# Layer 2 of a fused four-layer cross-attention kernel: the sums of softmax weights as products with ones

**Profiler page.** One profiled execution on the slowest core, in us unless ns is written; L12 is line 12 of the kernel. 1 busy time (PEld: TensorE's weight loads), 2 busy tenths in 40 slices (PEclk: granted clock), 3 DMA queues, 4 the chain that ended last, 5 costly groups with the idle time before them and its releaser, 6 DMA issues.

```text
span 404.3 us, 8673 instructions; the slowest of 8 cores (403.0 to 404.3 us)
## 1 busy us (share of the span) xinstructions
PE 395.2 (98%) x3173; PEld 338.2 (84%) x3173; DVE 275.6 (68%) x605; ACT 245.3 (61%) x594; POOL 93.7 (23%) x137
## 2 busy tenths in 40 slices
PE   7999999999999999999999999999999999999996
PEld 7788898988998889888898988978866987767695
DVE  3668678776777667687686754673695676698522
ACT  4466566566577475566656563862685765699510
POOL 0612154441435041361431433000000400100000
PEclk9999999999999999999999999999999999999999
DMA  7999998755442203952624252299750499900000
GB/s 173 204 303 227 224 311 242 245 171 198 140 173 106 105 2 119 305 202 107 208 89 172 105 208 106 46 315 315 255 194 4 128 300 269 311 2 3 0 3 23
DMA packets 15381, 66.84 MB, mean 165 GB/s; under 512 B 1430, under 2 KB 2678, under 8 KB 9068
## 3 DMA queue, kind: packets, MB, share of 16 engines
q1 hardware_dynamic: 15070, 65.93, 52.5%
q10 hardware_dynamic: 270, 0.37, 0.5%
HBM read 66.04 MB, written 0.25 MB: 164 GB/s over the span
## 4 chain that ended last, share of the span: by engine, by line
PE 88%; DVE 6%; DMA 3%; ACT 1%; issue 1%; SPq 0%; ACTq 0%
PE bank_proj L304 13%; PE bank_proj L306 13%; PE bank_proj L305 13%; PE bank_o L821 5%; PE bank_o L313 4%; PE bank_x L304 4%; PE bank_s L313 4%; PE bank_x L305 4%; PE bank_x L306 4%; PE bank_t L808 2%; PE bank_o L975 2%; PE bank_proj L934 2%; PE bank_s L951 2%; PE bank_t L951 2%; DVE piece_low L1428 2%; DMA raw<-in_ctxT 1%
## 5 line engine op out<-in xcount | busy, mean ns | idle before, releaser
L1428 DVE TENSOR_TENSOR piece_low<-raw,piece_high 128x512 fp32r<-128x512 f32 x123 | 84.5, 720 | 5.3 <-ACT piece_high L1140 4.0
L1140 ACT CAST piece_high<-raw 128x512 fp32r<-128x512 f32 x123 | 71.9, 620 | 4.9 <-DMA raw<-in_block 4.2
L1869 POOL TENSOR_SCALAR p<-p,rinv 112x376 f32<-112x376 f32 x32 | 39.3, 1228 | 146.1 <-DVE rinv L1556 146.1
L304 PE MATMUL bank_proj<-ctxT_high,piece_high 128*128 128x376 f32 (+1 forms) x140 | 47.7, 341 | 0.7 <-DVE ctxT_low L1562 0.7
L306 PE MATMUL bank_proj<-ctxT_high,piece_low 128*128 128x376 f32 (+1 forms) x140 | 47.1, 336 | 0.0
L305 PE MATMUL bank_proj<-ctxT_low,piece_high 128*128 128x376 f32 (+1 forms) x140 | 47.1, 336 | 0.0
L304 PE MATMUL bank_proj<-vblock_high,ctxT_high 128*126 128x512 f32 x108 | 43.2, 400 | 1.0 <-DVE vblock_low L1428 0.8
L306 PE MATMUL bank_proj<-vblock_high,ctxT_low 128*126 128x512 f32 x108 | 42.6, 395 | 0.0
L305 PE MATMUL bank_proj<-vblock_low,ctxT_high 128*126 128x512 f32 x108 | 42.5, 393 | 0.0
L1428 DVE TENSOR_TENSOR vblock_low<-raw,vblock_high 128x512 fp32r<-128x512 f32 x39 | 31.7, 823 | 13.9 <-ACT vblock_high L1140 13.9
L1222 ACT ACTIVATE p<-bank_s,nmx 112x376 f32<-112x376 f32 x32 | 18.4, 576 | 33.5 <-DVE nmx L1549 33.5
(11 more groups left out here) (268 smaller groups left out, 907.7 us busy)
## 6 DMA issues: line engine op xcount, KB each, us to landing
raw<-in_block SPq DMA_DIRECT2D x32, 1024.0 KB, 7.3
raw<-in_qw SPq DMA_DIRECT2D x7, 1024.0 KB, 7.9
raw<-in_m0up SPq DMA_DIRECT2D x4, 1024.0 KB, 6.0
raw<-in_m1up SPq DMA_DIRECT2D x4, 1024.0 KB, 8.2
raw<-in_block SPq DMA_DIRECT2D x8, 256.0 KB, 5.0
row<-in_rows SPq DMA_DIRECT2D x8, 224.0 KB, 11.6
raw<-in_qw SPq DMA_DIRECT2D x4, 256.0 KB, 4.6
raw<-in_l1q SPq DMA_DIRECT2D x1, 1024.0 KB, 10.2
```

The source lines that it names most:

```text
L304: pe.matmul(out, sh, mh, start=first, stop=False)
L1140: nc.scalar.copy(split_piece(u)[0], raw_piece(u)).then_inc(w_high, 1)
L1428: nc.vector.tensor_tensor(low, raw_piece(u), high, ALU.subtract).then_inc(w_split, 1)
L1869: nc.gpsimd.tensor_scalar(p[:, n % 2, 0:SKB], p[:, n % 2, 0:SKB], rinv[:, n % 2:n % 2 + 1], None, ALU.mult).then_inc(p_normed, 1)
```

**Old kernel.**

| what | value |
|---|---|
| time, median of 3 runs | 406.29 us (406.23 to 406.3) |
| the profiled execution's own time | 406.06 us |
| its span, slowest core | 404.3 us |
| PE busy | 395.2 us (98%) |
| DVE busy | 275.6 us (68%) |
| ACT busy | 245.3 us (61%) |
| granted TensorE clock | 1.0 |

**Reference program.**

```
q = (hidden_state @ Wq + bq).reshape(b, l, KVH, GROUPS, HD).transpose(0, 2, 3, 1, 4)
k = (encoder_hidden_state @ Wk + bk).reshape(b, s, KVH, HD).transpose(0, 2, 1, 3)
v = (encoder_hidden_state @ Wv + bv).reshape(b, s, KVH, HD).transpose(0, 2, 1, 3)
scores = jnp.einsum('bkgld,bksd->bkgls', q, k) * scale + encoder_attention_mask[:, :, None, :, :]
attn = jax.nn.softmax(scores, axis=-1)
out = jnp.einsum('bkgls,bksd->bkgld', attn, v).transpose(0, 3, 1, 2, 4).reshape(b, l, H)
x = out @ Wo + bo + hidden_state        # then a layer norm with gamma and beta
```

**Modification.** For layer 2 alone, the exponential no longer writes the sum of the weights. Instead each group's weighing is followed by 12 products of the same shape, whose stationary operand is a block of 32 columns, 16 of ones and 16 of zeros (which half depends on whether the group is even or odd), so that the sums arrive in PSUM on the partitions and in the layout of the weighed values. VectorE takes the reciprocal of that 128x112 block and multiplies. The spreading of the reciprocals, their turn and ScalarE's copy of it fall away in layer 2. In groups 1, 3 and 5 ScalarE copies out three of the four turned heads and VectorE one; the last group keeps its split of two and two. GpSimd fills the ones and zeros once. ScalarE's order of exponentials and copies is written anew to place the third copy.

```diff
@@ class Attention
+        self.summed = layer == "2"
         self.turns = []
         for k in range(groups + 2):
-            if self.ends(k - 2) is not None:
+            if self.ends(k - 2) is not None and not self.summed:
                 self.turns.append(("R", self.ends(k - 2)))
...
         heads = range(HG * group, HG * (group + 1))
-        return heads[1::2] if group == self.groups - 1 else heads[:HG // 2]
+        more = self.summed and group % 2 == 1
+        return heads[1::2] if group == self.groups - 1 else heads[:HG // 2 + more]
...
+        weighted = lambda at: slice(2 * (at % 2) * SQ, (2 * (at % 2) + 1) * SQ)
+        summed = lambda at: slice((2 * (at % 2) + 1) * SQ, 2 * (at % 2 + 1) * SQ)
...
@@ TensorE
+                def weigh_summed(a, i, values_of):
+
+                    s, at = small[a.layer], a.chunk(i)
+                    first, last = i % a.per == 0, i % a.per == a.per - 1
+                    for t in range(a.tiles):
+                        for r in range(HG):
+                            pe.matmul(obank[band(r), weighted(at)], values_of(i, t, r),
+                                      pts[0:KW, (HG * i + r) % PSLOTS, t, :], start=(t == 0 and first), stop=False)
+                    for t in range(a.tiles):
+                        for r in range(HG):
+                            mm = pe.matmul(obank[band(r), summed(at)], ones[:, i % 2, :],
+                                           pts[0:KW, (HG * i + r) % PSLOTS, t, :], start=False,
+                                           stop=(t == a.tiles - 1 and last))
+                    mm.then_inc(s["pv_done"], 1)
...
                     elif a.layer == "2" and i == 0:
                         pe.wait_ge(v3_out, 1)
+                        pe.wait_ge(ones_made, 1)
+                    if a.summed:
+                        weigh_summed(a, i, values_of)
+                        return
...
-                        if a.ends(k - 2) is not None:
+                        if a.ends(k - 2) is not None and not a.summed:
                             turn_scales(a, a.ends(k - 2))
...
@@ ScalarE
+                    accumulate = {} if a.summed else {"accum_out": sums[:, n:n + 1]}
                     nc.scalar.activation(ps[:, n % PSLOTS, 0:a.keys], ps[:, n % PSLOTS, 0:a.keys], ACT.Exp, scale=-1.0,
-                                         bias=nms[:, n % PSLOTS:n % PSLOTS + 1], accum_out=sums[:, n:n + 1]
-                                         ).then_inc(s["exp_done"], 1)
+                                         bias=nms[:, n % PSLOTS:n % PSLOTS + 1], **accumulate).then_inc(s["exp_done"], 1)
...
-                        if a.ends(k - 2) is not None:
+                        if a.ends(k - 2) is not None and not a.summed:
                             scales_out(a, a.ends(k - 2))
                         mine = a.act_turns(k - 1) if k - 1 < a.groups else ()
                         for n in mine[:1]:
                             weights_out(a, n)
                         if k < a.groups:
                             weights(a, HG * k)
-                        for n in mine[1:]:
+                        for n in mine[1:2]:
                             weights_out(a, n)
                         if k < a.groups:
-                            for r in range(1, HG):
+                            weights(a, HG * k + 1)
+                        for n in mine[2:]:
+                            weights_out(a, n)
+                        if k < a.groups:
+                            for r in range(2, HG):
                                 weights(a, HG * k + r)
...
@@ VectorE
+                    if a.summed:
+                        nc.vector.reciprocal(scales[:, at % 2, :], obank[:, summed(at)]).then_inc(s["recip"], 1)
+                        dve.wait_ge(s["recip"], at + 1)
+                        nc.vector.tensor_tensor(featT[:, at, :], obank[:, weighted(at)], scales[:, at % 2, :], ALU.mult
+                                                ).then_inc(s["feat_done"], 1)
+                        return
...
                             weights_out(a, first_turn)
-                            scales_made(a, a.ends(k - 1))
+                            if not a.summed:
+                                scales_made(a, a.ends(k - 1))
...
-                            weights_out(a, HG * (k - 1) + 2)
-                            weights_out(a, HG * (k - 1) + 3)
+                            for n in a.dve_turns(k - 1):
+                                weights_out(a, n)
...
@@ GpSimd
+                for odd in range(2):
+                    nc.gpsimd.memset(ones[:, odd, 16 * (1 - odd):16 * (2 - odd)], 0.0)
+                    step = nc.gpsimd.memset(ones[:, odd, 16 * odd:16 * (odd + 1)], 1.0)
+                step.then_inc(ones_made, 1)
```

More of the change, by code:

```diff
@@ L373, in program @@
         v1 = late("v1", [KW, 4, D])
+        ones = late("ones", [KW, 2, 32])
         gf, g = qf, qs
@@ L403, in program @@
         bias_k_high, bias_k_split = sem("bias_k_high"), sem("bias_k_split")
-        mask_made, late_pads = sem("mask_made"), sem("late_pads")
+        mask_made, late_pads, ones_made = sem("mask_made"), sem("late_pads"), sem("ones_made")
         cols_turned, colsT_out, colsT_stored, brow_loaded = (sem(n) for n in ("cols_turned", "colsT_out", "colsT_stored",
@@ L1690, in attend @@
                         for r in range(HG):
-                            if r == 2 and a.ends(k - 1) is not None:
+                            if r == 2 and a.ends(k - 1) is not None and not a.summed:
                                 scales_made(a, a.ends(k - 1))
```

**Outcome.** The edit cost 1.5% of the run time.

The changed kernel takes 412.54 us (412.26 to 413.01, 4 runs) against 406.3 us for the kernel before: a ratio of 1.0148, 95% interval 1.0132 to 1.0165, 6.2 us slower.

What follows compares the result with a forecast made beforehand. TensorE was taken to bound layer 2's attention, with ScalarE and VectorE close behind. Products +5.7, turns -1.0, last reciprocal +0.3 and relief -0.5 gave +4.5 us: 410.8 us, range 408.9 to 411.9 us.

Steps and rivals of the forecast that it cites:

- The main cause of the loss: Layer 2's attention: TensorE sets the pace, so 12 added products per group on it outweigh relief of other engines; +4.5 us overall.
- the price of the wide reciprocal: VectorE, 128x112 reciprocal per chunk: priced at the multiplication's 266 ns, only the last on the path, +0.3 us.
- The products with ones: TensorE, layer 2's attention: each group's 12 products cost as much as its weighing, 0.71 us, eight times, +5.7 us.
- What the change takes away: Layer 2's attention: turns of the spread reciprocals removed, -1.0 us, and relief of ScalarE and VectorE, -0.5 us.
- the four turns of the spread reciprocals: TensorE, layer 2's attention: removing them takes 0.25 us off the chain four times, -1.0 us.
- the relief of ScalarE and VectorE: Layer 2's attention: gives back time only in the first steps and the drain, where these engines end the waits; -0.5 us.
- The rival: Layer 2's attention: ScalarE limits, products run in TensorE's waits, ScalarE saves some 0.3 us per step; about 404.5 us; faster: 0.05.
- The 3.40 us: Two neighbouring profile steps of layer 2's attention, 3.40 us each: TensorE busy 3.25 and 3.40 us, ScalarE 3.31 and 3.33.

**Why the prediction was wrong.**

Forecast were 410.8 us, 408.9 to 411.9, from +4.5 us; measured were 412.54 us, +6.2 us. The direction was right, the size was not, and the time lies above the range.

**The main cause of the loss, right.** The forecast held that TensorE sets the pace of layer 2's attention (called the stage here, from the first score product to the last output product) and that 96 more products with ones on TensorE make the loss. The stage grew by 6.07 us, and the products are 4.29 us of it. With two thirds of them left out the kernel took 409.11 us instead of about 412, and the stage 3.07 us less; with all left out, beside a cheap operation for the reciprocal, the stage fell from 35.47 to 31.18 us.

**The step that failed: the price of the wide reciprocal, and where it counts.** I had priced the reciprocal of 128x112 elements by the multiplication of the same shape, 266 ns, and put it on the path only once, at the end: +0.3 us. It takes 851 ns. With a plain copy of 267 ns in its place the stage took 2.24 us less (37.71 to 35.47 us) and the kernel 409.61 us: at the price that I had assumed, the time would have been inside the range. The placing was wrong because the price was. Before the change the first two chunks were finished 0.52 us before TensorE started the weighing that waits for them, the third 0.37 us before. Of each, 0.15 us pass even where TensorE does wait (371.21 to 371.36 in the changed kernel), so the slack was 0.37 us twice and 0.23 us once. A second operation of 0.3 us from start to start fitted in twice and cost 0.08 us in the third chunk. The reciprocal takes 0.88 us from its start to that of the multiplication and fits nowhere: against a short operation TensorE loses 0.53, 0.53 and 0.59 us in the first three chunks and 0.58 us at the end. A reciprocal of 112x8 elements stood in the groups by line of the kernel before:

```profile
L1654 DVE RECIPROCAL invs<-sums 112x8 f32<-112x8 f32 x4 | 0.8, 196 | 0.0
```

and layer 1 of the same kernel has one of 112x4 elements in the same place of the program:

```profile
L1654 DVE RECIPROCAL invs<-sums 112x4 f32<-112x4 f32 x4 | 0.7, 171 | 0.0
```

The four further columns cost 25 ns, 6.3 ns each. An estimate from these two rows would have been 196 + 104 x 6.3 = 0.85 us, the measured time, so the forecast could have had it. With a step so short it is in part luck that it comes out so near: the reciprocals of one column, 164 ns, against those of 8 give 4.6 ns per column and 0.67 us. Either would have been far from 266 ns.

Two reciprocals of 8 and 112 columns give (851 - 196) / 104 = 6.3 ns for each further column, with the operand in SBUF in one and in PSUM in the other; copies and multiplications of all 112 columns took 266 to 275 ns. The Trainium skill, VectorE: DVE Perf Modes, under "First, the fixed hardware budget", tells of `Reciprocal` as an iterative divide with a repeat count of 8 on the first two of the engine's eight ALU slices, where an addition needs one slice. The 851 ns beside the multiplication's 275 ns fit that; that it is the reason, no run here shows.

**The products with ones, 5.7 us forecast, 4.3 us measured.** I took the 0.71 us that the chain gives a weighing for each of the eight sets. That piece reaches to the start of the next operation, which has another shape. In the changed kernel a weighing followed by the products with ones takes 0.57 to 0.60 us from start to start, and the pair 1.29 us (367.38 to 368.67) up to the next turn, so the second set adds 0.58 us, 4.6 us in all. The remaining 0.3 us are waits in the first two steps that the products fill.

**What the change takes away, 1.5 us forecast, 0.84 us measured.** I had 1.0 us for the four turns of the spread reciprocals, 0.25 us of the chain each, and 0.5 us for the relief of ScalarE and VectorE. Without any products with ones, and with one VectorE copy to finish a chunk (267 ns, as the multiplication before), the stage took 30.80 us against 31.64 us before: 0.84 us. Taken from one weighing's start to the next, three of the four steps that had held such a turn got 0.10 to 0.11 us shorter and not 0.25. The other 0.5 us lie in the first two steps, where the first of the four turns and ScalarE's copy of it had stood on the chain that ended last. Rows of the kernel before (start us, us, what):

```profile
357.40 0.26 PE bank_t L959
357.68 0.26 ACT scales L1334
358.07 0.48 PE bank_t L951 x3
```

The accumulator reads cost nothing when put back into the changed kernel (37.70 us), and with two copies of turned weights on each engine instead of three on ScalarE in some groups the stage kept its 37.71 us. Both were tried with the products with ones in place. Whether the reads are a part of the 0.5 us, where no such products fill the first steps, is not shown.

**The sum.** Work removed -0.84, a second short operation at the end of each chunk +0.39 (31.18 against 30.80 us, where I had 0.3), the products with ones +4.29, the reciprocal's length beyond a short operation +2.24: +6.08 us, where the stage grew by 6.07. That the parts add up is no proof of them, since each is the difference of two kernels that follow each other from before to after; in another order waits could fall to another part. The forecast for the same four parts was -1.5 + 0.3 + 5.7 + 0 = +4.5 us. The first and the third were off by 0.7 and 1.4 us in opposite directions; the 2.24 us that the forecast had not at all are what took the time out of the range. It was luck that the other two errors hid part of it: had only the reciprocal been wrong, the forecast would have been -0.84 + 0.39 + 4.29 = +3.8 us, further off than +4.5.

**The rival was wrong.** It held that ScalarE, busy 3.3 of 3.4 us, was the limit and that the products would run in TensorE's waits, for 404.5 us. Only 0.3 us of waits were filled, and 32 reads with 6.1 us of ScalarE's busy time came back at no cost. The 3.40 us were equal cuts of time; from one weighing to the next the steps before the change took 2.88 and 3.85 us in turn, with TensorE busy all of both.

**What stays open.** How the 0.5 us of the first two steps split between the turn, ScalarE's copy of it, VectorE's spreading and the accumulator reads was not tried. Nor was another place for the reciprocal: the products with ones of a chunk end at 368.74 us, VectorE is idle for 0.90 us up to 369.21, yet the reciprocal starts at 370.05, behind two copies. Put ahead of them it might leave the path in the first three chunks, or delay the turns that wait for these copies. Nor was a second PSUM bank for every other chunk, with which a weighing might not have to wait for the chunk before it.

**What to carry to other kernels.**

Price an operation by a row of the same operation and derive a price per column from two sizes of it; the shape alone says little, since a reciprocal and a multiplication of 128x112 took 851 and 275 ns here. When an operation gets longer in a loop of engines in lockstep, look for the slack at the place where its result is awaited: 0.37 us of slack swallowed a second operation of 0.3 us whole and not one of 0.88 us, which came out into every chunk. A piece of the critical chain is not what a further piece of its kind adds: 0.71 us of the chain stood for 0.58 us, and 0.25 us for 0.10. And relief for engines that are not the limit was worth nothing here while work was added to the one that is: 6.1 us of accumulator reads made no difference.

**What the runs showed of the hardware.**

- VectorE's reciprocal of 128x112 float32 elements from PSUM took 851 ns, a copy of the same block 267 ns, a multiplication 275 ns; reciprocals of 112x8, 112x4 and 112x1 from SBUF took 196, 171 and 164 ns.
- Twelve float32 products of 126x32 by 126x112 on four bands of 32 output partitions, 24 records of 259 ns each, added 0.58 us from start to start when they followed twelve of the same shape; followed by an operation of another shape such a set was 0.71 us of the chain.
- The stage repeats from core to core within some hundredths of a microsecond, while whole times of one kernel, run four times, differ by 0.5 to 1.4 us; a stretch between two fixed instructions resolved 0.4 us that single whole times did not.
